# Half waits for scores and projection, two N products ahead of the first scores, and a group's positions behind the last projection

## What was changed

The scores and the projection wait for each half of their inputs where they waited for all of them. The mask is transposed before the first x M product, and the token mask is copied earlier on VectorE; two of the eight N products stand before the first scores. After the attention, the positions of group index 6 are taken behind the last projection on TensorE, in another bank, and its places behind the last residual on VectorE.

```diff
--- before.py
+++ after.py
@@ -488,7 +488,7 @@
 
         def small_ps(r, positions):
 
-            return banks[:, 6 if r < G - 2 or (r == G - 2 and not positions) else 3 if r == G - 2 else 7, :]
+            return banks[:, 6 if r < G - 2 or (r == G - 2 and not positions) else 7, :]
 
         def route_transposes(pe, r):
 
@@ -1230,6 +1230,9 @@
                 for k in range(NMB):
                     m_low(k)
                 inverses(slice(0, 3))
+                dve.wait_ge(s_mt, 1)
+                step(dve.tensor_copy(mask_tok[:], banks[:, 0, 0:TILES]))
+                dve.sem_inc(s_mtok)
                 context(0, 1)
                 dve.wait_ge(s_tanh, 1)
                 dve.tensor_scalar(consts[:, 2:3], inv_of[:, 0:1], inv_of[:, 1:2], SCORES_SCALE, ALU.mult, ALU.mult).then_inc(s_factor, 1)
@@ -1253,9 +1256,6 @@
                 step(dve.tensor_scalar(wmx_all[:, 0:1], wmx_all[:, 0:1], wmx_all[:, 1:2], float(P), ALU.mult, ALU.mult))
                 powers(slice(3, 4), wmx_all[:, 0:1])
                 dve.sem_inc(s_nscale)
-                dve.wait_ge(s_mt, 1)
-                step(dve.tensor_copy(mask_tok[:], banks[:, 0, 0:TILES]))
-                dve.sem_inc(s_mtok)
                 context_rows(0, 1)
                 inverses(slice(3, 4))
                 step(dve.tensor_tensor(consts[:, 3:4], inv_of[:, 3:4], inv_of[:, 1:2], ALU.mult))
@@ -1480,9 +1480,9 @@
                         output(t - 2, i - 2)
 
                 low(0, 0)
-                route_places(dve, r)
                 outputs_low(Q * G - 1)
                 residual(G - 1)
+                route_places(dve, r)
 
                 r = G - 1
                 for t in range(TA):
@@ -1589,14 +1589,12 @@
                     b = u // Q % 2
                     if u % Q == 0:
                         pe.wait_ge(s_cscale, u // Q + 1)
-                    pe.wait_ge(s_xmd, HU * (u + 1))
-                    if u == 0:
-                        pe.wait_ge(s_msplit, NMB)
                     if u == 0:
                         pe.wait_ge(s_msplit, NMB)
                     if u >= 2:
                         pe.wait_ge(s_pta, u - 1)
                     for hp in range(HP):
+                        pe.wait_ge(s_xmd, HU * u + 2 * hp + 2)
                         for bt in range(NB):
                             for n, (x, c) in enumerate(((xm[0], ctx_t_hi[b]), (xm[0], ctx_t_lo[b]), (xm[1], ctx_t_hi[b]))):
                                 mm = pe.matmul(sp_ps[:, hp, bt * S:(bt + 1) * S], x[:, hp, :, bt, :].rearrange("p c t -> p (c t)"),
@@ -1607,13 +1605,14 @@
 
                     q = v % Q
                     if 0 in js:
-                        pe.wait_ge(s_oh, 4 * (v + 1))
-                        pe.wait_ge(s_ol, 4 * (v + 1))
                         if v == 0:
                             pe.wait_ge(s_nsplit, NNB)
                         if q == 0 and v >= Q:
                             pe.wait_ge(s_x1, v // Q)
                     for j in js:
+                        if j in (0, J // 2):
+                            pe.wait_ge(s_oh, 4 * v + 2 + 2 * (j // (J // 2)))
+                            pe.wait_ge(s_ol, 4 * v + 2 + 2 * (j // (J // 2)))
                         for hh in range(HU):
                             h = HU * q + hh
                             for n, (o, w) in enumerate(((o_hi, n_hi), (o_lo, n_hi), (o_hi, n_lo))):
@@ -1651,24 +1650,27 @@
                                                start=True, stop=True)
                         mm.then_inc(s_pv, 1)
 
+                pe.wait_ge(s_mrf, 1)
+                pe.wait_ge(s_msplit, 1)
+                pe.transpose(banks[:, 0, 0:TILES], mask_rows_f[:], ident[0:TILES, 0:TILES]).then_inc(s_mt, 1)
                 x_m(0)
                 pe.wait_ge(s_iota, IOTAS)
                 pe.wait_ge(s_small, 48)
+                pe.wait_ge(s_wv, 16)
+                pe.wait_ge(s_wo, 16)
+                pe.wait_ge(s_mtok, 1)
+                pe.wait_ge(s_msplit, 2)
+                for i in range(2):
+                    n_product(i)
 
                 for u in range(Q * G):
                     g, q = u // Q, u % Q
                     more = u + 1 < Q * G
                     scores(u)
-                    if u == 0:
-                        pe.wait_ge(s_mrf, 1)
-                        pe.transpose(banks[:, 0, 0:TILES], mask_rows_f[:], ident[0:TILES, 0:TILES]).then_inc(s_mt, 1)
                     if more:
                         x_m(u + 1)
                     if u == 0:
-                        pe.wait_ge(s_wv, 16)
-                        pe.wait_ge(s_wo, 16)
-                        pe.wait_ge(s_mtok, 1)
-                        for i in range(NNB):
+                        for i in range(2, NNB):
                             n_product(i)
                     if u >= 2:
                         project(u - 2, (0,))
@@ -1744,6 +1746,7 @@
                     if t == L_TURN:
                         route_transposes(pe, G - 1)
                     if t == L_LOGITS:
+                        pe.wait_ge(s_posr, G - 1)
                         route_logits(pe, G - 1)
                     if t == L_POSITIONS:
                         route_positions(pe, G - 1)
@@ -1760,6 +1763,7 @@
                         product(g_ps, 0, e[i], i).then_inc(s_gate, 1)
                         if first and i == 0:
                             project(Q * G - 1, range(J))
+                            route_positions(pe, G - 2)
                         if not (first and i == 0):
                             inner_t(t - 1)
                         if not (last and i == many - 1):
@@ -1781,8 +1785,6 @@
                 pe.wait_ge(s_pta, Q * G)
                 rows_t(0, 0, 1)
                 head_outputs(Q * G - 1)
-                route_positions(pe, G - 2)
-                pe.wait_ge(s_posr, G - 1)
                 pe.wait_ge(s_fsp, 9 * E)
                 for turn in range(TA // U):
                     tiles(turn * U, turn + 1, True, False)
```

## The computation

```python
q = (text_hidden @ Wq)...; k = (vision_tokens @ Wk)...; v = (vision_tokens @ Wv)...
scores = jnp.einsum('bhtd,bhsd->bhts', q, k) / scale
attn = jax.nn.softmax(jnp.where(mask, scores, -jnp.inf), axis=-1)
out = jnp.einsum('bhts,bhsd->bhtd', attn, v)        # then: out @ Wo
...
routing = jax.nn.softmax(x @ gate_w.T + gate_b) + expert_bias
topk_w, topk_idx = jax.lax.top_k(routing, TOP_K)
for e in range(E):
    g, u = jnp.split(x @ w_gate_up[e].T, 2, axis=1)
    out = out + (silu(g) * u) @ w_down[e].T * comb[:, e:e + 1]
...
x = x + jnp.tanh(g_xattn[0]) * _L0_xattn_ref(_layernorm(x), ctx_1024, mask, ...)
x = x + jnp.tanh(g_ffn[0]) * _L0_ffn_ref(_layernorm(x), ...)
```

## Baseline

| | us |
|---|---|
| median of 3 runs | 857.04 (855.64 to 859.54) |
| the profiled execution | 856.23, span 854.4 |
| TensorE matmul busy | 788.2 (92%) |
| VectorE busy | 642.4 (75%) |
| ScalarE busy | 463.8 (54%) |
| GpSimd busy | 403.8 (47%) |
| chain that ended last | TensorE 71%, VectorE 16%, ScalarE 5%, issue 4% |

### Profiler output for the unedited kernel

How to read it: one execution, slowest core, us unless ns; L and a number is a source line. 1 busy time by engine, 2 the same in 40 slices (tenths; PEclk the granted TensorE clock), 3 DMA queues, 4 the chain that set the end, 5 groups by cost and what they waited for, 6 DMA issues and landing times.

```text
span 854.4 us, 20882 instructions
## 1 busy us (share of the span) xinstructions
PE 788.2 (92%) x7117; PEld 586.3 (69%) x7118; DVE 642.4 (75%) x1372; ACT 463.8 (54%) x1535; POOL 403.8 (47%) x526
## 2 busy tenths in 40 slices
PE   5689999689999999999999999789999999999994
PEld 4356676466776776777777767667767777777773
DVE  5886899987988988988888877667687555555553
ACT  1386676455776776767767765734433333333331
POOL 2012155856636636645555553234466444444444
PEclk9799999799999999999999999999999999999998
DMA  8906711003003003003002001113467544432441
GB/s 266 326 7 208 212 36 32 1 2 102 8 2 105 6 5 104 4 18 93 2 29 83 1 15 62 33 62 77 70 127 148 107 75 73 73 63 52 71 65 19
DMA packets 58791, 60.74 MB, mean 71 GB/s; under 512 B 8913, under 2 KB 52561, under 8 KB 58705
## 3 DMA queue, kind: packets, MB, share of 16 engines
q1 hardware_dynamic: 42976, 42.19, 17.9%
q0 software_dynamic: 14304, 16.87, 11.3%
q10 hardware_dynamic: 1424, 0.55, 0.3%
HBM read 36.28 MB, written 25.13 MB: 72 GB/s over the span
## 4 chain that ended last, share of the span: by engine, by line
PE 71%; DVE 16%; ACT 5%; issue 4%; POOL 2%; DMA 1%; SPq 0%; DVEq 0%; ACTq 0%; POOLq 0%
PE banks L1582 15%; PE banks L1717 15%; PE banks L1620 14%; PE banks L1735 8%; PE banks L1650 5%; PE banks L1602 4%; PE banks L1725 2%; PE banks L1634 2%; DVE big L1159 2%; DVE big L1187 2%; PE banks L1710 2%; ACT big L979 2%; ACT big L993 1%; ACT big L967 1%; DMA big<-in_wq_t 1%
## 5 line engine op out<-in xcount | busy, mean ns | idle before, releaser
L1620 PE MATMUL banks<-mn,big 128*128 128x256 f16 x1536 | 179.1, 274 | 4.3 <-DVE big L1187 4.3
L922 POOL DMA_INDIRECT out<-big,mn x78 | 121.3, 1556 | 130.4 <-DVE big L1468 116.1
L1582 PE MATMUL banks<-xt_hi,mn 128*128 128x512 f16 x512 | 161.6, 388 | 17.5 <-DVE big L1187 11.8
L979 ACT ACTIVATE big<-big,nmax 128x64 f32<-128x64 f32 x512 | 170.1, 337 | 13.6 <-DVE nmax L1174 13.6
L1620 PEld LDWEIGHTS banks<-mn,big 128*128 128x128 f16 x1536 | 150.6, 98 | 28.6 <-issue 4.9
L1717 PE MATMUL banks<-big,mn 128*128 x936 | 165.2, 313 | 4.6 <-DVE mn L1460 2.7
L1046 ACT ACTIVATE mn<-banks,t_sc 128x352 f32<-128x352 f32 x78 | 43.2, 554 | 164.9 <-PE banks L1717 164.8
L967 ACT ACTIVATE big<-banks 128x1024 f16<-128x1024 f32 x64 | 64.8, 1013 | 114.1 <-PE banks L1582 114.1
L1717 PEld LDWEIGHTS banks<-big,mn 128*128 128x128 f16 x936 | 90.0, 98 | 42.1 <-issue 7.2
L1464 DVE TENSOR_TENSOR mn<-banks,mn 128x384 f16<-128x384 f32 x78 | 43.5, 558 | 91.5 <-ACT mn L1040 91.4
L891 POOL TENSOR_TENSOR big<-big,rinv 128x1024 f32<-128x1024 f32 x32 | 60.9, 1902 | 95.8 <-DVE rinv L1181 86.9
(11 more groups left out here) (222 smaller groups left out, 1271.9 us busy)
## 6 DMA issues: line engine op xcount, KB each, us to landing
mn<-expert_rows SPq DMA_DIRECT2D x78, 129.0 KB, 2.1
big<-in_w_gu_t SPq DMA_DIRECT2D x8, 704.0 KB, 7.1
out<-x_res SPq DMA_DIRECT2D x8, 512.0 KB, 3.2
x_res<-in_x SPq DMA_DIRECT2D x7, 512.0 KB, 9.8
expert_rows<-big SPq DMA_DIRECT2D x17, 129.0 KB
big<-in_wq_t SPq DMA_DIRECT2D x4, 512.0 KB, 11.0
ctx_t_s<-in_ctx_t SPq DMA_DIRECT2D x8, 256.0 KB, 3.0
ctx_s<-in_ctx SPq DMA_DIRECT2D x8, 256.0 KB, 3.5
```

What stands on the lines that cost most here:

```text
L922: pool.indirect_dma_start(out_rows, bass.IndirectOffsetOnAxis(ap=xg[i][:, D + 1:D + 2].bitcast(I32), axis=0), ys[i], None, bounds_check=B ...
L979: e = act.activation(one, one, ACT.Exp, bias=nmax[:, i:i + 1], accum_out=rsum[:, i:i + 1])
L1582: mm = pe.matmul(xo_ps[:, hh, :], w[:, kc, h, :], r[:, kc, :], start=(n == 0), stop=(n == 3 * KC - 1))
L1620: mm = pe.matmul(acc[:, j, :], o[:, hh, j * P:(j + 1) * P], w[:, h, :], start=(h == 0 and n == 0 and j % 2 == 0), stop=(h == H - 1 and n = ...
```

## A guess before measuring

The prediction took TensorE (92% busy) to bound the kernel. From 857.0 us it took 1.1 off for the first scores and added 2.0 for the stall, some of it absorbed: 857.9 us, range 853.8 to 861.5.

## Timing with the edit

Run time stayed within half a per cent, up by 0.25%.

| | before | after |
|---|---|---|
| median, us | 858.05 (22 runs, 855.64 to 860.74) | 859.90 (22 runs, 857.22 to 865.22) |
| ratio | | 1.0025, 95% interval 1.0015 to 1.0035 |
| the profiled execution, us | 856.23 | 861.52 |

The kernel became slower by a quarter of a per cent, about 2.1 us. The profiled execution after the change is one of the longer ones, so its own distance to the one before (5.3 us) is more than the change costs in the median.

A forecast was written before the change was run, and what follows sets the result against it.

The forecast's parts named there:

- The gain at the turn: Turn to the experts: low halves start at 565.0 instead of 566.1; residual 2.3 us earlier, tiles gain about 1.9 us.
- The stall: Turn to the experts: behind later scatters, Newton steps end near 589 instead of 584.0; VectorE stands some 4.5 us.
- The price of the stall: Turn to the experts: little slack in TensorE's queue, so about 2.3 us net lost; the sum counts 2.0.
- The early gain: First scores: two N products fill a 2.7 us wait; scores end about 1.0 us sooner, 1.1 us off, should survive.
- Nothing from the half waits in the steady groups: Steady groups: part of 4.3 us in three waits could return; largest hidden by the softmax chain, so nothing counted.
- The sum: Whole kernel: 857.0 - 1.1 + 2.0 = 857.9 us; chance 0.78 of staying within 0.5%.
- the projection's half waits (1.25 us): Last projection, at the turn to the experts: it starts after two of the four low halves, 1.25 us.
- The way to a slower time: GpSimd near 83 to 92 us eats early gain; late Newton steps delay last group's routing, second tile table: 862.5 us.

## Review

### Why the prediction held at the turn, and where it missed

The main cause of the outcome is the place of one small step. The positions and places of group index 6 went behind the last projection and residual; GpSimd makes that group's slots and eight scatters from them, and only then the Newton steps of the last group's layer norm. Counted from VectorE's first low part of the expert stage, the last scatter was issued 7.5 us later than before; VectorE stood 4.16 us for the Newton result, TensorE 2.9 us for VectorE. With positions and places put back alone the kernel took 854.87 us, 0.43% under the kernel before; with that part alone added to the kernel before it took 860.50, 0.36% over it; with the part kept, but the last group's routing two tiles later and the stores that would then block the row loads moved, it took 854.69, 0.35% under. So it is the wait, and not the move as such, that costs; what those last two edits do without the move was not measured. By the ratios the late positions and places put 5.8 us on, and the rest of the change takes 3.7 us off, which leaves the 2.1 us measured.

*The gain at the turn* (residual 2.3 us sooner, tiles 1.9 us sooner). Right in size. From the first low part on VectorE to the residual went from 9.58 us to 7.21, and to the second tile's low part from 10.78 to 8.98 (574.65 - 565.67).

*The stall* (Newton steps end near 589, VectorE stands 4.5 us). Right: they ended at 589.9, which is 588.8 when counted from the first low part as it stood before, and VectorE stood 4.16 us. That GpSimd cannot do the short Newton steps ahead of the scatters follows from its program's order: the seed was ready at 579.9 and the steps began at 586.3, behind the last scatter. The Trainium skill, Perfetto Trace Analysis, section "Tensor Engine Instruction (MATMUL, LD_WEIGHTS)", says that VectorE, ScalarE and GpSimd take their work strictly first in, first out. The trace agrees: 6.4 us passed between seed and first step.

*The price of the stall* (the turn loses 2.0 to 2.3 us net, though a stall of 4.5 us and a gain of 1.9 us would leave 2.6). This term was mis-sized, because it priced only the time in which TensorE stands and not its clock afterwards. Two traces with the same 2.9 us wait differ here. In the changed kernel with only the N products put back the granted clock stayed at 1.00, and the sixth tile, counted from the first low part, came 1.4 us later than before the change, and 2.8 us later than with positions and places put back, which is about the wait itself. In the changed kernel itself it fell to 0.54 over 6 us, and the sixth tile came 4.3 us later than before (5.7 us later than with them put back); the six matmuls of one expert product took 1.97 us where they take 1.06 at the full clock. The median of the kernel before with only the late positions and places, 3.1 us over the kernel before, lies between 1.4 and 4.3; how often the clock falls there is not shown, since each kernel has one trace. The Trainium skill, TensorE: Matmul & The Clock Gate, section "HAM oscillation — how this bites in real kernels", describes longer waits of TensorE, for DMA, after which the next work starts at the lower clock. In the changed kernel's trace the clock fell already behind the 2.9 us here; the trace with 1.00 shows that it need not happen.

*The early gain* (1.1 us off at the first scores, and it should survive). The first half of this was right: counted from the first x M product, the first masking starts 11.1 us in, 12.4 before. The second half failed in the trace. The six N products that stayed behind still wait for the same low halves; with two of them taken out TensorE had nothing to do for 3.8 us, where it had 0.3, and the granted clock from 47 to 50 us was 0.50, 1.00 before. The 1.3 us of lead became 0.9 us of delay at the last of the first six N splits, counted in the same way. That is not so in each execution: the trace of the kernel with the last routing two tiles later, in which the N products stand as in the changed kernel, kept the full clock here and was 1.8 us ahead of the kernel before at that split. No trace shows the gain at the turn either: from the first x M product to VectorE's first low part of the expert stage, the kernel with half waits and earlier mask alone took 537.7 us, and the kernel before with only the late positions and places, whose early part is unchanged, took 537.7 as well. With positions and places put back, the kernels with two N products in front and with all eight behind took 854.87 and 854.76 us.

*Nothing from the half waits in the steady groups.* Right for the traces: between 215 and 540 us the waits of TensorE are the same before and after to a tenth of a microsecond. But half waits and the earlier mask alone took 0.46% off the kernel before (0.29 to 0.63), 3.9 us, against 1.1 us forecast for the early part and a little over 1 for the projection's halves. In its trace the expert stage, from the first low part on, is 1.3 us shorter, and the stage ahead of it 1.0 us shorter, which is within what traces differ there anyhow. These two traces are of a shorter execution of the kernel before (856.23 us, median 858.05) and a longer one of the other (855.76, median 854.76), so they can't show the whole gain. Where the rest of it comes from is open.

*The sum* of 857.9 us against a median before of 857.0 meant 0.9 us slower; measured were 2.1. That the two lie so near is in part luck, because two terms were too small and their errors cancel. With the projection's half waits (1.25 us) counted to the rest of the change, the forecast had about 2.4 us off for the rest and 3.3 us on for the late positions and places; measured were 3.7 off and 5.8 on.

*The way to a slower time* (the GpSimd stretch near 83 to 92 us eats the early gain, and the late Newton steps lead to a further wait at the second tile table). Neither is the cause. The stretch was 9.2 us against 8.7, but it was 9.2 as well in the kernel before with only the late positions and places, which reached the expert stage 0.9 us sooner than the kernel before. And from the sixth tile's scatter to the last tile's it took 244.0 us after the change and 244.1 before, so no further wait came.

### What to carry to other kernels

When a step is moved behind others on one engine, follow what it releases through the program order of the next engine: here a 0.4 us step pushed eight scatters, 10 us of GpSimd's time, in front of a 3.5 us chain on which the tile loop depended. An idle gap of TensorE that is filled at one place may open at the place that the work came from, and a gap's price is its length and what the clock does behind it. An experiment that moves the user of a late result has to be read for the next wait that it makes, before its time is taken as a verdict.

### What the runs showed of the hardware

The same wait of TensorE, 2.9 us in the same place of the program, was followed by the full granted clock in one execution, by about a microsecond of it and then 0.50 for some 3 us in another, and by 0.50 at once for some 6 us in a third; between the first and the last of these the sixth tile differs by 2.9 us (41.7 against 38.8 us from the first low part), with the same program from there on. Eight transposes and the six matmuls behind them, at the lower level:

```profile
591.37 1.97 PE L498 MATMUL banks<-ident,big 128*128 128x128 f32 x8 [2.86 <-DVE big L474]
593.13 1.97 PE L1719 MATMUL banks<-big,mn 128*128 x6
```

in the trace where it fell a microsecond later, so that only the second row is slow:

```profile
592.62 1.09 PE L498 MATMUL banks<-ident,big 128*128 128x128 f32 x8 [2.88 <-DVE big L474]
593.64 1.94 PE L1717 MATMUL banks<-big,mn 128*128 x6
```

and in the trace that kept the clock:

```profile
589.12 1.09 PE L498 MATMUL banks<-ident,big 128*128 128x128 f32 x8 [2.87 <-DVE big L474]
590.15 1.07 PE L1716 MATMUL banks<-big,mn 128*128 x6
```
